# Expert outputs of tiles 10 to 13 as three rounded products, down weights in six parts, and a wait for constants on another engine

### What is the reference?

```python
def _L0_attn_ref(x, w_gate, w_up, w_down):
    s = jax.nn.silu(jnp.einsum('bsh,ih->bsi', x, w_gate))
...
    k = int(K_FACTOR * I)
    _, idx = jax.lax.top_k(-jnp.abs(s), k)
...
    flat = flat.at[rows, idx.reshape(B * S, k)].set(0.0)
...
    s = s * jnp.einsum('bsh,ih->bsi', x, w_up)
    return jnp.einsum('bsi,hi->bsh', s, w_down)
...
        h = jax.nn.silu(xt @ w1 + b1) * (xt @ w2 + b2)
        return (y + ge[:, None] * (h @ w3 + b3), None)
...
    z = jax.nn.silu(xt @ sw1 + sb1) * (xt @ sw2 + sb2) @ sw3 + sb3
...
    return (y + z).reshape(shape)
...
g = _silu(_L0_ffn_ref(xn, ...))
x = x + s * g
```

### What does the change do?

- The y of tiles 10 to 13 is made as three rounded products. ScalarE rounds `w3` to its high part; VectorE makes the high and low parts of `hT` and the low part of `w3`. TensorE waits for these parts.
- The down weights come in six parts of up to two chunks instead of four of up to four. They are issued after steps 2, 4, 6, 8, 10 and 11 of the expert loop; before, two went ahead of the loop and two after step 1.
- Reloads of turned tiles 0 and 1 move to steps 10 and 14, that of tile 2 behind the last y stores. The turned tile 4 is stored in quarters at steps 11 to 14, tile 5 after the loop.
- The wait for nine constants moves from ScalarE's first square root to VectorE's first row variances. ScalarE now rounds all four last-piece weights ahead of the transposed rows 0 and 1.
- The transposes of tile 6 no longer wait for an earlier split.

```diff
+    SPLIT_Y = range(10, 14)
...
-        DOWN_PARTS = [(slice(0, P), slice(k, min(k + 4, IC - 1))) for k in range(0, IC - 1, 4)] + \
+        DOWN_PARTS = [(slice(0, P), slice(k, min(k + 2, IC - 1))) for k in range(0, IC - 1, 2)] + \
                      [(slice(0, I_LAST), slice(IC - 1, IC))]
...
             sp.wait_ge(S["up_psum"], NT * NP_)
-            load_down_part(0)
-            load_down_part(1)
-            LOADED_AT = {9: 0, 12: 1, 14: 2}
+            DOWN_AT = {2: 0, 4: 1, 6: 2, 8: 3, 10: 4, 11: 5}
+            LOADED_AT = {10: 0, 14: 1}
...
-                if j == 1:
-                    load_down_part(2)
-                    load_down_part(3)
+                if j in DOWN_AT:
+                    load_down_part(DOWN_AT[j])
+                if 11 <= j < 15:
+                    store_quarter(4, j - 11)
...
+            load_turned(2)
             for b in range(2):
                 sp.wait_ge(y_stored[b], (n_extra + FULL_PAIRS) * 16)
...
-            store_turned(4)
+            store_turned(5)
...
             def ln_root(b):
-                if b == 0:
-                    act.wait_ge(S["const_ready"], 9)
                 first, end = BATCHES[b]
...
             for k in range(HC):
-                if k == 2:
-                    transposed_high(0)
                 nc.scalar.activation(proj(w_high)[:, k, I + E - LAST_COLS:], wg_last[:, k, :], ACT.Copy
                                      ).then_inc(S["w_high_ready"], 1)
-            transposed_high(1)
+            for t in range(2):
+                transposed_high(t)
...
+            def high_w3(j):
+                act.wait_ge(w3_loaded[j % 4], j // 4 * 16 + 16)
+                nc.scalar.activation(w3_high[:, j % 2, :], w3[:, j % 4, :], ACT.Copy).then_inc(S["w3_high_ready"], 1)
...
                     if p + 1 < FULL_PAIRS:
                         copy_xgT(j + 2, b)
+                    if j in SPLIT_Y:
+                        high_w3(j)
...
                 first, end = BATCHES[b]
+                if b == 0:
+                    dve.wait_ge(S["const_ready"], 9)
...
+            def split_hT(j):
+
+                at = j - SPLIT_Y.start + 1
+                V.scalar_tensor_tensor(hT_high[:, j % 2, :], bank[2 + j % 2][:, P:2 * P], tile_b12[:, 1, j:j + 1],
+                                       sil[:, j % 2, :], ALU.add, ALU.mult).then_inc(S["hT_high_ready"], 1)
+                dve.wait_ge(S["hT_high_ready"], at)
+                dve.wait_ge(S["hT_ready"], j + 1)
+                V.tensor_tensor(hT_low[:, j % 2, :], hT[:, j % 2, :], hT_high[:, j % 2, :].bitcast(F32),
+                                ALU.subtract).then_inc(S["hT_split"], 1)
+                dve.wait_ge(S["w3_high_ready"], at)
+                V.tensor_tensor(w3_low[:, j % 2, :], w3[:, j % 4, :], w3_high[:, j % 2, :].bitcast(F32), ALU.subtract
+                                ).then_inc(S["w3_split"], 1)
...
                 mul_h(j, j % 2)
+                if j in SPLIT_Y:
+                    split_hT(j)
                 for k in LOW_AFTER[j]:
                     low_down(k)
...
+                if isinstance(j, int) and j in SPLIT_Y:
+                    pe.wait_ge(S["hT_split"], j - SPLIT_Y.start + 1)
+                    pe.wait_ge(S["w3_split"], j - SPLIT_Y.start + 1)
+                    product3(bank[4 + b][:], hT_high[:, b, :], hT_low[:, b, :], w3_high[:, b, :], w3_low[:, b, :], True,
+                             True).then_inc(S["y_psum"], 1)
+                    return
...
-                    pe.wait_ge(S["sdT_split"], 3 * (t - 1) + q + 1)
+                    if t > TURNED:
+                        pe.wait_ge(S["sdT_split"], 3 * (t - 1) + q + 1)
```

More of the change, by code:

```diff
@@ L113, in gated_block_kernel @@
         rb_all = sb("rb_all", [P, 2, E])
-        xg_more, sdT_high, mix_g, xnT_high = overlay(
-            [("xg_more", [P, 2, H], F32)], [("sdT_high", [P, 2, IC * P], F32R), ("mix_g", [P, 2, H], F32)],
+        xg_more, w3_gap, w3_high, sdT_high, mix_g, xnT_high = overlay(
+            [("xg_more", [P, 2, H], F32), ("w3_gap", [P, H], F32), ("w3_high", [P, 2, H], F32R)], [("sdT_high", [P, 2, IC * P], F32R), ("mix_g", [P, 2, H], F32)],
             [("xnT_high", [P, NT, HC, P], F32R)])
-        w12_more, sdT_low, x_end, xnT_low = overlay([("w12_more", [P, 2, W12], F32)],
+        w12_more, w3_low, sdT_low, x_end, xnT_low = overlay([("w12_more", [P, 2, W12], F32), ("w3_low", [P, 2, H], F32R)],
                                           [("sdT_low", [P, 2, IC * P], F32R), ("x_end", [P, 2, H], F32)],
@@ L227, in gated_block_kernel @@
         hT = sb("hT", [P, 2, P])
+        hT_high, hT_low = (sb(n, [P, 2, P], F32R) for n in ("hT_high", "hT_low"))
         y_sb = sb("y_sb", [P, 2, H])
@@ L237, in gated_block_kernel @@
         names = """const_ready x_loaded0 x_loaded1 x_loaded2 router_loaded gate_w_loaded0 gate_w_loaded1 gate_w_loaded2 b3_loaded
-            up_w_loaded0 up_w_loaded1 up_w_loaded2 shared_loaded down_w_loaded0 down_w_loaded1 down_w_loaded2 down_w_loaded3
+            up_w_loaded0 up_w_loaded1 up_w_loaded2 shared_loaded down_w_loaded0 down_w_loaded1 down_w_loaded2 down_w_loaded3 down_w_loaded4 down_w_loaded5
             ln_var ln_root xn_ready xn_stored xnT_psum xnT_high_ready xnT_split w_high_ready w_split last_split
@@ L246, in gated_block_kernel @@
             w12_loaded0 w12_loaded1 w12_loaded2 w12_loaded3 w3_loaded0 w3_loaded1 w3_loaded2 w3_loaded3 xg_loaded0 xg_loaded1 xg_loaded2 xg_loaded3 xgT_psum xgT_ready
-            h_psum sil_ready hT_ready y_psum y_ready y_stored0 y_stored1 all_y_stored y_zero y_zeroed w12_free
+            h_psum sil_ready hT_ready hT_high_ready hT_split w3_high_ready w3_split y_psum y_ready y_stored0 y_stored1 all_y_stored y_zero y_zeroed w12_free
             up_psum su_ready s_turned turned_stored0 turned_stored1 turned_stored2 turned_stored3
@@ L260, in gated_block_kernel @@
         gate_w_loaded = [S[f"gate_w_loaded{c}"] for c in range(NP_)]
-        down_w_loaded = [S[f"down_w_loaded{n}"] for n in range(4)]
+        down_w_loaded = [S[f"down_w_loaded{n}"] for n in range(6)]
         up_w_loaded = [S[f"up_w_loaded{c}"] for c in range(NP_)]
@@ L384, in load_down_part, with store_quarter @@
                              ).then_inc(down_w_loaded[n], 16)
-            def store_turned(t):
[L388 to L393, removed]
+            def store_quarter(t, quarter):
+                sp.wait_ge(S["s_turned"], t + 1)
+                rows, q = turned[t * I:(t + 1) * I, :], quarter * BLOCK
+                sp.dma_start(rows[:, q:q + BLOCK].rearrange("(c a) b -> a c b", a=BLOCK),
+                             s[q:q + BLOCK, t, :].rearrange("p (c b) -> p c b", b=BLOCK)
+                             ).then_inc(turned_stored[t % 4], 16)
+            def store_turned(t):
+                for quarter in range(P // BLOCK):
+                    store_quarter(t, quarter)
             def load_turned(t):
@@ L461, in _ @@
                     load_turned(t + 4)
-                if t + 5 < TURNED:
-                    store_turned(t + 5)
             for half in range(2):
@@ L706, in copy_y @@
                 nc.scalar.activation(y_sb[:, b, :], bank[4 + b][:], ACT.Copy).then_inc(S["y_ready"], 1)
+            def high_w3(j):
+                act.wait_ge(w3_loaded[j % 4], j // 4 * 16 + 16)
+                nc.scalar.activation(w3_high[:, j % 2, :], w3[:, j % 4, :], ACT.Copy).then_inc(S["w3_high_ready"], 1)
             def high_down(k):
-                act.wait_ge(down_w_loaded[k // 4 if k < IC - 1 else 3], 16)
+                act.wait_ge(down_w_loaded[k // 2 if k < IC - 1 else 5], 16)
                 rows = slice(0, P if k < IC - 1 else I_LAST)
```

### What did one profiled run look like?

How to read it: one execution, slowest core, us unless ns; L and a number is a source line. 1 busy time by engine, 2 the same in 40 slices (tenths; PEclk the granted TensorE clock), 3 DMA queues, 4 the chain that set the end, 5 groups by cost and what they waited for, 6 DMA issues and landing times.

```text
span 294.8 us, 4249 instructions
## 1 busy us (share of the span) xinstructions
PE 283.1 (96%) x1461; PEld 235.9 (80%) x1461; DVE 233.4 (79%) x478; ACT 136.9 (46%) x222; POOL 85.5 (29%) x82
## 2 busy tenths in 40 slices
PE   6699999999999999999999996999999999999995
PEld 6489887888788888888888984888768878778895
DVE  2999588899969999797999894498288296888882
ACT  2477465479297000486667423667592020222200
POOL 3008300068710112000001252260055155565500
PEclk9999999999999999999999997999999999999999
DMA  7918991000370034316668997996776989996631
GB/s 259 344 76 267 334 408 63 1 0 3 101 286 0 2 107 143 144 16 229 98 98 168 218 366 235 336 358 222 232 218 200 252 238 284 260 326 206 193 111 36
DMA packets 63672, 54.81 MB, mean 186 GB/s; under 512 B 36432, under 2 KB 46528, under 8 KB 63648
## 3 DMA queue, kind: packets, MB, share of 16 engines
q1 hardware_dynamic: 59232, 41.89, 46.8%
q0 software_dynamic: 4416, 12.63, 13.7%
HBM read 37.67 MB, written 16.83 MB: 185 GB/s over the span
## 4 chain that ended last, share of the span: by engine, by line
PE 86%; DMA 5%; DVE 5%; ACT 1%; issue 1%; SPq 1%; DVEq 0%; ACTq 0%
PE bank L1254 25%; PE bank L1256 24%; PE bank L1255 24%; PE bank L1364 7%; DMA slot_y<-y_sb 4%; PE bank L1373 3%; PE bank L1336 2%; DVE stats L802 1%; DMA s<-x 1%; PE bank L1411 1%; DVE xnT_low L788 1%; DVE mag_rows L823 1%; DVE w_low L794 1%; SPq L383 1%; ACT L613 0%
## 5 line engine op out<-in xcount | busy, mean ns | idle before, releaser
L1254 PE MATMUL bank<-w_high,xnT_high 128*128 128x512 f32 (+2 forms) x192 | 72.2, 376 | 1.6 <-DVE xnT_low L788 1.0
L1256 PE MATMUL bank<-w_high,xnT_low 128*128 128x512 f32 (+2 forms) x192 | 71.5, 372 | 0.0
L1255 PE MATMUL bank<-w_low,xnT_high 128*128 128x512 f32 (+2 forms) x192 | 71.5, 372 | 0.0
L1254 PEld LDWEIGHTS bank<-w_high,xnT_high 128*128 128x128 f32 x192 | 36.0, 188 | 8.8 <-DVE xnT_low L788 2.0
L600 ACT ACTIVATE act_junk<-mag_rows,cur 128x1376 bf16<-128x1376 f32 x25 | 36.1, 1443 | 12.4 <-DVE cur L991 6.6
L1255 PEld LDWEIGHTS bank<-w_low,xnT_high 128*128 128x128 f32 x192 | 36.1, 188 | 5.7
L1256 PEld LDWEIGHTS bank<-w_high,xnT_low 128*128 128x128 f32 x192 | 36.0, 188 | 5.5
L1254 PE MATMUL bank<-w_high,sdT_high 128*128 128x512 f32 (+3 forms) x99 | 37.0, 373 | 0.2 <-DVE sdT_low L1186 0.2
L1256 PE MATMUL bank<-w_high,sdT_low 128*128 128x512 f32 (+3 forms) x99 | 36.6, 369 | 0.0
L1255 PE MATMUL bank<-w_low,sdT_high 128*128 128x512 f32 (+3 forms) x99 | 36.5, 369 | 0.0
L766 ACT ACTIVATE mix_g<-mix_g 128x512 f32<-128x512 f32 x8 | 5.1, 632 | 50.1 <-DVE mix_g L1204 50.1
(11 more groups left out here) (203 smaller groups left out, 519.9 us busy)
## 6 DMA issues: line engine op xcount, KB each, us to landing
turned<-s SPq DMA_DIRECT2D x24, 172.0 KB, 4.5
slot_y<-y_sb SPq DMA_DIRECT2D x1, 4096.0 KB, 17.9
slot_y<-y_sb SPq DMA_DIRECT2D x16, 256.0 KB, 4.6
s<-turned SPq DMA_DIRECT2D x6, 640.0 KB, 5.3
s<-w_gate_t SPq DMA_DIRECT2D x2, 1024.0 KB, 11.6
xn_rows<-mag_rows SPq DMA_DIRECT2D x1, 2048.0 KB, 9.0
w_raw<-w_up_t SPq DMA_DIRECT2D x2, 1024.0 KB, 6.4
w<-expert_w SPq DMA_DIRECT2D x4, 512.0 KB, 4.3
```

Source lines behind the costliest of these rows:

```text
L1254: TE.matmul(dst, stat_high, mov_high, start=first, stop=False)
L1255: TE.matmul(dst, stat_high, mov_low, start=False, stop=False)
L1256: return TE.matmul(dst, stat_low, mov_high, start=False, stop=last)
```

### What were the times without the change?

| what | value |
|---|---|
| time, median of three runs | 296.62 us |
| the profiled execution's own time, and its span | 296.58 us, 294.8 us |
| busy share of the span: TensorE, VectorE, ScalarE | 96%, 79%, 46% |
| TensorE busy from 178 to 186 us, and granted clock there | 5.19 of 8.00 us, 0.79 |
| TensorE busy from 168 to 178 and from 186 to 196 us, granted clock | 10.00 of 10.00 us each, 1.00 |
| DMA share from 168 to 178, and from 186 to 196 us | 1.02, 1.01 |
| y of tile 10: start, and start of the next projection | 201.52 us, 202.38 us |
| first four rounded 512-column products of the down stage: starts | 215.36, 215.70, 215.93, 216.17 us |

### What happened to the run time?

The edit saved 0.66% of the run time.

The changed kernel took 295.54 us (median of 19 runs, 292.80 to 298.10) beside 299.72 us for the kernel before in the same calls. The comparison is 0.9934 of the kernel before, 95% interval 0.9905 to 0.9964, or some 2 us less. Every comparison in this text leaves out runs over 1.5% above the fastest of their kernel; the kernel before has many of those, so the medians of all runs lie further apart than the ratio. A second comparison, made later, gave 1.0051 (0.9995 to 1.0108), with medians over all runs of 295.98 and 297.18 us. By these two ratios the change is worth between nothing and 2 us, where 3.8 us were forecast. The profiled execution took 296.25 us, its span is 294.4 us (before: 296.58 and 294.8 us).

What follows compares the result with a forecast made beforehand. TensorE was taken to bound the kernel nearly everywhere (86% of the chain of waits). Minus 4.2, minus 1.1 and plus 1.0 us summed to minus 4.3, 292.3 us; plus 0.5 for crowding gave 292.8 us, range 290.3 to 296.3.

Steps and rivals of the forecast that it cites:

- The early table load: Kernel start: with one wait less ahead of it, ScalarE's 1.28 us table load runs early; minus 1.1 us.
- The gap of 2.8 us and its low clock: Expert stage: smaller down parts from step 2 on end TensorE's 2.81 us stand and 1.4 us clock loss; minus 4.2 us.
- The split of y into three rounded products: Expert stage: added VectorE operations delay y of tiles 10 and 11, each y gets shorter; plus 1.0 us net.
- Crowded transfers: Expert steps 6 to 11, where the DMA share was already 1.01: transfers now crowd there; plus 0.5 us.
- That the end moves with the start of the down stage: Down stage to end: the sum counted time won earlier in full, with no term for losing it; sum minus 4.3 us.
- The strongest way to the other side: Later expert steps: delayed y stores bring back the 2.8 us stall, VectorE's split doubles it; 298 us, no chance of its own.

### Why was the prediction wrong?

**The main cause.** The changed kernel gains 0 to 2 us (0.9934 of the time before in one comparison, 1.0051 in another) and not the forecast 3.8, because the stores and reloads of the turned tiles (those that VectorE transposes in blocks) were moved into the last expert steps, and this costs much or all of what the other parts bring. With those transfers at their old places and all else as changed, the kernel took 293.11 us beside 295.98 us for the whole change on one chip (0.9914 beside 1.0051 of the time before), and 0.9879 on another. Of some 296 us, 0.9914 and 0.9879 are 2.5 and 3.6 us less than before: near the forecast. The cost was measured for the moves together. With the stores alone put back the ratio was 1.0114 (two runs), with the reloads alone put back 1.0053, so how the cost divides and how it arises stay open.

**The early table load, minus 1.1 us: right.** With one wait less ahead of it, ScalarE's table load was to run before the row variances are there. It ran at 0.79 us instead of 5.84 us. The first product started 1.22 us earlier and the expert stage 1.21 us earlier; over the nine profiles with this part the first product starts 0.4 to 1.4 us earlier. With this part alone the kernel took 0.9946 (0.9901 to 0.9990) of the time before.

**The gap of 2.8 us and its low clock, minus 4.2 us: right as far as tile 10.** Behind the early down weights a copy of y waited 6.97 us for a store, and TensorE stood 2.81 us; smaller and later parts were to end that, and did. When TensorE came to the transposes ahead of y of tile 10, it led by 5.6 us, 4.4 of it from here. The six down parts alone gave 0.9897 of the time before (0.9815 to 0.9978).

**The split of y into three rounded products, plus 1.0 us: not settled.** I had hT of tile 10, the input of its y, ready 1.0 us ahead, by VectorE's order. In the changed kernel's first trace silu came late, since ScalarE's copy waited 2.44 us for a store; hT started at 196.27 us, the split ended about 1.3 us after hT did, TensorE stood 2.08 us, and the granted clock was 0.50 and 0.65 for the next products. The expert stage, from its first projection to the down stage, took 52.56 us there and 49.84 us in a profile without the split, 2.7 us less. But six profiles with the split have 50.81 to 52.81 us and three without it, with the same six down parts, have 49.84 to 52.03 us, so one pair does not size it. In the time, the whole change without the split took 0.9939 of the time before, beside 0.9934 with it: TensorE then waits in the down stage.

**Crowded transfers, plus 0.5 us: the step that failed.** This term was for transfers that crowd the steps 6 to 11. The moves of the turned tiles, most of them to steps 11 to 14 and behind, had no term of their own, and measured 2.9 us on one chip. In the changed kernel's traces, the reload of step 14 is issued behind a quarter store, its second piece in 2.19 and 2.10 us instead of 0.76; the store of y of tile 13 waits for it in SyncE's order, the last copy of y waits for that store, and the shared product and the mix wait for the last copy. With the moves undone, that piece took 0.85 us in one profile and the last copy came 1.2 us earlier than in the changed kernel's profile of the same chip. That this route is the whole cost is not shown: these two profiles are 1.4 us apart and not 2.9, their first gathers of y start at 221.60 and 221.44 us, and with the stores alone put back the piece took 0.76 us and no gain was measured.

**That the end moves with the start of the down stage: not in every trace.** The sum took every microsecond won ahead of that stage as won. In three traces where the first gather of y came about 11 us or more after the stage began, the rest was 81.0 to 82.6 us long, against 78.8 to 79.9 us in seven others.

**The strongest way to the other side** said that down parts and quarter stores delay stores of y and that the stall comes back at 298 us. The mechanism came, at tile 10 and at the last stores; the time did not reach 298 us.

### What carries over to other kernels?

A transfer that is moved to fill quiet steps has a place in an issue order: look at what is issued right behind it, and whether a buffer or a later stage hangs on that. A lead won in one stage counts only as far as every input of the next stage comes earlier too; compare the start of the stage with the arrival of its last input, before and after. Try the parts of a combined change one by one and by twos, since here two of them pay, one is not told apart from nothing, and a fourth takes back much or all of what they bring.

### What did the runs show of the hardware?

A table load can run ahead of the wait of the function that needs it. With only the wait for the variances left in front of the square root, the load ran at 0.79 us in all nine profiles; with the wait for constants in front as well, it ran at 5.84 and 5.86 us in two, after the variances. It took 1.28 us each time. The Trainium skill, "ScalarE: Activation LUTs", section "What ACT_TABLE_LOAD costs", states about 1283 ns, with which the trace agrees, and a drain of about 1380 ns on top of it for a switch of sets; here, with ScalarE idle before the load, the square root of the kernel before started 0.01 us after the load's end, and taking the load off the path moved the first product by 1.22 us, so for such a load these runs show no drain, and the measurement decides.

Quarter stores of 172 KB are slow for their size: from 200 to 212 us of the changed kernel (issues: operation, count, KB each, median us to landing)

```profile
DMA packets 7811, 2.75 MB, mean 229 GB/s; under 512 B 5677, under 2 KB 7198, under 8 KB 7810
...
slot_y<-y_sb SPq DMA_DIRECT2D x3, 256.0 KB, 3.1
turned<-s SPq DMA_DIRECT2D x4, 172.0 KB, 4.4
```

5677 of 7811 packets are under 512 bytes, and 172 KB take 4.4 us where 256 KB of y take 3.1. The Trainium skill, "DMA: Bandwidth & Descriptors", section "Why small descriptors are slow (HBM only)", states a fixed cost for each packet and descriptor; the trace agrees, with these two times, though other transfers were in flight and no run changed the packets alone.

A stand of TensorE was not always followed by a low clock. After 2.08 us at y of tile 10 in the changed kernel, the granted clock from 198 to 204 us was 0.72; after 2.04 us at the same place with the moves undone, it was 1.00.

I had not expected the transposes of tile 6 to hold TensorE. With the constants and the down parts alone, and so with the old wait for an earlier split in front of these transposes, one profiled execution, that of 302.52 us, has:

```profile
264.91 2.58 PE L1408 MATMUL bank<-ident,s 128*128 128x128 f32 x11 [7.34 <-DVE sdT_low L1183]
```

ScalarE waited 9.08 us there for the reload of a turned tile. In a profile of 294.32 us with the constants alone, the same transposes waited 0.81 us, behind ScalarE's 1.94 us for such a reload. The changed kernel leaves the wait of these transposes out; what that is worth by itself was not tried.
